# One-core layer of a pairwise long convolution and a gated feed-forward block: rows and stores on two queues, and ScalarE normalising three steps' rows

**Trace summary.** How to read it: one execution, slowest core, us unless ns; L and a number is a source line. 1 busy time by engine, 2 the same in 40 slices (tenths; PEclk the granted TensorE clock), 3 DMA queues, 4 the chain that set the end, 5 groups by cost and what they waited for, 6 DMA issues and landing times.

```text
span 745.4 us, 9223 instructions
## 1 busy us (share of the span) xinstructions
PE 722.3 (97%) x3342; PEld 590.0 (79%) x3342; DVE 409.1 (55%) x517; ACT 242.6 (33%) x687; POOL 237.3 (32%) x198
## 2 busy tenths in 40 slices
PE   8996999999999999999999999999999999999996
PEld 7674788878888878888888888888888888888884
DVE  3879687675675644747455564756544532222222
ACT  3555544444344332333233232332332111111110
POOL 3424243422442424442344233532441111211210
PEclk9999999999999999999999999999999999999999
DMA  4342676675756956754555555645544455455522
GB/s 148 107 128 68 204 276 224 199 262 209 247 183 208 307 206 225 231 181 135 192 193 187 205 194 156 230 137 170 194 180 169 170 198 197 173 213 219 224 76 56
DMA packets 55053, 139.43 MB, mean 187 GB/s; under 512 B 7552, under 2 KB 27008, under 8 KB 46816
## 3 DMA queue, kind: packets, MB, share of 16 engines
q1 hardware_dynamic: 50304, 113.60, 45.4%
q10 hardware_dynamic: 4704, 25.23, 8.8%
HBM read 109.25 MB, written 29.56 MB: 186 GB/s over the span
## 4 chain that ended last, share of the span: by engine, by line
PE 87%; DVE 4%; issue 3%; SPq 2%; ACT 2%; DMA 1%; POOL 1%; POOLq 0%; DVEq 0%; ACTq 0%
PE ps L960 46%; PE ps L981 22%; PE ps L911 11%; PE ps L863 5%; PE ps L899 3%; DMA toep<-kpad 1%; DVE oT L712 1%; DVE xn L741 1%; DVE prod L690 0%; DVE prod L694 0%; SPq L422 0%; SPq L359 0%; SPq L349 0%; SPq L415 0%; DVE acc L785 0%
## 5 line engine op out<-in xcount | busy, mean ns | idle before, releaser
L960 PE MATMUL ps<-hT_hi,gu_hi 128*128 128x512 f32 x512 | 213.3, 417 | 0.0
L504 POOL TENSOR_TENSOR a_lo<-a_full,a_hi 128x512 fp32r<-128x512 f32 x64 | 82.8, 1293 | 373.8 <-ACT a_hi L602 373.8
L960 PE MATMUL ps<-hT_hi,gu_lo 128*128 128x512 f32 x512 | 200.5, 392 | 0.0
L960 PE MATMUL ps<-hT_lo,gu_hi 128*128 128x512 f32 x512 | 199.8, 390 | 0.0
L785 DVE TENSOR_TENSOR acc<-ps,acc 128x512 f32<-128x512 f32 x128 | 88.0, 688 | 102.9 <-PE ps L981 102.9
L776 DVE TENSOR_TENSOR a_full<-ps,a_full 128x512 f32<-128x512 f32 x64 | 44.2, 691 | 164.3 <-PE ps L960 164.3
L960 PEld LDWEIGHTS ps<-hT_hi,gu_lo 128*128 128x128 f32 x512 | 96.1, 188 | 20.8
L960 PEld LDWEIGHTS ps<-hT_lo,gu_hi 128*128 128x128 f32 x512 | 96.3, 188 | 20.4
L960 PEld LDWEIGHTS ps<-hT_hi,gu_hi 128*128 128x128 f32 x512 | 96.2, 188 | 20.4 <-DVE hT_lo L763 0.2
L981 PE MATMUL ps<-d_hi,a_hi 128*128 128x512 f32 x256 | 105.1, 411 | 1.4 <-POOL a_lo L504 1.4
L543 ACT ACTIVATE ysb<-ps 128x256 f32<-128x256 f32 x128 | 49.8, 389 | 158.0 <-PE ps L911 126.3
(11 more groups left out here) (61 smaller groups left out, 754.6 us busy)
## 6 DMA issues: line engine op xcount, KB each, us to landing
gu_hi<-gu_parts SPq DMA_DIRECT2D x24, 1024.0 KB, 6.5
gu_lo<-gu_parts SPq DMA_DIRECT2D x24, 1024.0 KB, 8.9
d_hi<-d_parts SPq DMA_DIRECT2D x24, 512.0 KB, 3.5
d_lo<-d_parts SPq DMA_DIRECT2D x24, 512.0 KB, 4.5
wnat<-in_L_ffn_w_gate_up SPq DMA_DIRECT2D x32, 256.0 KB, 3.4
gu_parts<-gu_hi ACTq DMA_DIRECT2D x8, 1024.0 KB, 3.9
gu_parts<-gu_lo ACTq DMA_DIRECT2D x8, 1024.0 KB, 6.8
toep<-kpad SPq DMA_DIRECT2D x22, 192.0 KB, 2.9
```

The source lines that it names most:

```text
L504: nc.gpsimd.tensor_tensor(lo, a_full[:, c, 0:columns(p)], hi.bitcast(F32), ALU.subtract).then_inc(a_split, 1)
L960: ins = nc.tensor.matmul(ps[:, UP_BANK if up else GATE_BANK, 0:columns(p)], w_gu[w % 2][a][:, at:at + P], hT_cols(b, steps[0], 0, columns( ...
```

**Starting point.**

- median of 3 runs: 747.94 us (747.74 to 748.52)
- the profiled execution's own time: 747.16 us
- its span: 745.4 us
- TensorE matmul busy: 722.3 us (97%)
- VectorE busy: 409.1 us (55%)
- ScalarE busy: 242.6 us (33%)
- GpSimd busy: 237.3 us (32%)
- mean granted clock of TensorE: 1.000 of full speed
- queues' mean rate: 187 GB/s

**Reference program.**

```python
def xattn(k, v, q, ssm_kernel, D, head_dim):          # k = v = ctx, q = layernorm(x)
    kv = jnp.einsum('bhil,bhjl->bijhl', k_, v_)
    y = irfft(rfft(kv, n=2 * L) * rfft(ssm_kernel, n=2 * L), n=2 * L)[..., :L]
    out = y + kv * D[None, None, None, :, None]
    out = jnp.einsum('bijhl,bhil->bjhl', out, q_)
def ffn(h):
    gate, up = jnp.split(jnp.einsum('bsh,oh->bso', h, w_gate_up), 2, axis=-1)
    return jnp.einsum('bsi,hi->bsh', silu(gate) * up, w_down)
x = x + xattn(ctx, ctx, layernorm(x), ssm_kernel, D, 8)
x = x + ffn(layernorm(x))
```

**Change tried.** At the start the kernel row and half of the first step's ctx rows stay on or move to SyncE's queue; the skip, the other half and the first x rows go to ScalarE's, the x rows in one transfer for each block. The second step's rows are loaded with one transfer for each block. The first Toeplitz matrix comes in two halves, and the first two convolutions wait for one half only. VectorE instead of GpSimd forms the first head's pair products; the second step's statistics are taken before the first slot. The convolutions of the heads before the short form use four PSUM banks instead of two. TensorE's filler matmuls are 8 and 6 instead of 10 and 28. The queries of steps 1 and 2 and the hidden rows of step 0 are normalised by ScalarE (scale and bias), with the bias formed by GpSimd. In two slots of the feed-forward part the transposes of new hidden rows come behind the second up projection. In the last slot the down projection does its first half for all four blocks before its second, in four banks, and the last stores are shared by both queues: the blocks of the last step but one in one transfer each.

```diff
...
+        def y_bank(g, j):
+            return (Y_BANK, Y_BANK + 1, D_BANK, D_BANK + 1)[j]
+        def d_bank(p, i):
+            return D_BANK + (i % 2 if p < len(PASSES) - 1 else i - blocks_to[p])
...
+        def multiply_pairs(eng, g):
+            c = head_view(cT, g % STEP_HEADS, CW)
+            o = kv[g % 2][:, :].rearrange("p (a w) -> p a w", w=PAIRS)
+            od = o[:, :, 0:DIAG * HD].rearrange("p a (d i) -> p a d i", i=HD)
+            step_a = STEP_HEADS * CW
+            eng.tensor_tensor(od, _pattern(c, [(step_a, JB), (0, DIAG), (1, HD)]),
+                              _pattern(c, [(step_a, JB), (1, DIAG), (1, HD)]), ALU.mult)
+            eng.tensor_tensor(o[:, :, DIAG * HD:PAIRS], c[:, :, 0:DIAG], c[:, :, DIAG:2 * DIAG],
+                              ALU.mult).then_inc(kv_ready, 1)
+        def scalar_query(n):
+            return n in (1, 2)
+        def scalar_hidden(n):
+            return n == 0
...
+        def closing_behind(s):
+            return closing(s) if s - LAG < GROUPS else None
+        def closing_ahead(s):
+            return closing(s) if s - LAG >= GROUPS else None
...
-            return n if n < STEPS and s % STEP_HEADS == (1 if n < ACC_STEPS else 2) else None
+            return n if 1 < n < STEPS and s % STEP_HEADS == (1 if n < ACC_STEPS else 2) else None
...
+                    if n == 1:
+                        sp.dma_start(cnat[:, bb, :], block_rows(ctx, n, bb)).then_inc(c_loaded[bb], 16)
+                        continue
...
+                    if n == 1:
+                        sp.dma_start(acc_of(n, bb), block_rows(x, n, bb)).then_inc(x_loaded[bb], 16)
+                        continue
...
-            for bb in range(BB):
-                for b in range(BLOCK_BATCHES):
-                    sp.dma_start(batch_of(cnat[:, bb, :], b), batch_rows(ctx, 0, bb, b)).then_inc(c_loaded[bb], 16)
+            sp.dma_start(k_loaded, ssm_kernel).then_inc(kp_loaded, 16)
+            for b in range(BLOCK_BATCHES):
+                sp.dma_start(batch_of(cnat[:, 0, :], b), batch_rows(ctx, 0, 0, b)).then_inc(c_loaded[0], 16)
             sp.wait_ge(kp_ready, 2)
             sp.dma_start(kpad[:, 0:KROW], kp[:, 0:KROW]).then_inc(kpad_written, 16)
             sp.wait_ge(kpad_written, 16)
-            load_toep(0)
-            for bb in range(BB):
-                for b in range(BLOCK_BATCHES):
-                    sp.dma_start(batch_of(acc_of(0, bb), b), batch_rows(x, 0, bb, b)).then_inc(x_loaded[bb], 16)
+            sp.dma_start(toep[0][:, 2 * P:L], toeplitz(0, 2 * P, 2 * P)).then_inc(toep_near, 16)
+            sp.dma_start(toep[0][:, 0:2 * P], toeplitz(0, 0, 2 * P)).then_inc(toep_loaded[0], 16)
             load_toep(1)
...
-                    second = n % TILE_STEPS if end[n] < len(PASSES) - 1 else 0
-                    if end[n] == p - 1 - second:
+                    second = n % TILE_STEPS
+                    if end[n] == p - 1 - second and end[n] < len(PASSES) - 1:
                         store_step(n)
                     if end[n] == p - 1 - 2 * second and n + ACC_STEPS < STEPS:
                         load_x(n + ACC_STEPS)
-            sp.wait_ge(stored, ROW_INC * STEPS * BB)
+            sp.wait_ge(added, blocks_to[-1] - 3)
+            sp.dma_start(block_rows(out, STEPS - 2, 0), acc_of(STEPS - 2, 0)).then_inc(stored, 16)
+            sp.wait_ge(added, blocks_to[-1] - 1)
+            for b in range(BLOCK_BATCHES):
+                sp.dma_start(batch_rows(out, STEPS - 1, 0, b), batch_of(acc_of(STEPS - 1, 0), b)).then_inc(stored, 16)
+            sp.wait_ge(stored, ROW_INC * (STEPS - TILE_STEPS) * BB + 2 * (16 + ROW_INC))
...
+                if g == 1:
+                    pool.wait_ge(q_normed, BB)
                 if g > 1:
...
+                multiply_pairs(nc.gpsimd, g)
...
+                share = scalar_query(count - 1) if lo else scalar_hidden(count - 1)
+                powered, part = (x_powered, 1) if lo else (h_powered, 0)
                 nc.gpsimd.tensor_tensor(rstd[:, lo:lo + BB], vareps[:, lo:lo + BB], minus_half[:, lo:lo + BB],
-                                        ALU.pow).then_inc(done, 1)
+                                        ALU.pow).then_inc(powered if share else done, 1)
+                if share:
+                    pool.wait_ge(powered, count if part == 0 else count - 1)
+                    nc.gpsimd.tensor_tensor(share_of_mean[:, lo:lo + BB], less_mean[:, lo:lo + BB], rstd[:, lo:lo + BB],
+                                            ALU.mult).then_inc(done, 1)
...
-            pair_products(0)
...
-                    bank, done = (0, 0, 1, 0)[j], (1, 3, 5, 6)[j]
+                    bank, done = Y_BANK + (0, 0, 1, 0)[j], (1, 3, 5, 6)[j]
                 else:
-                    bank, done = j % 2, j + 1
+                    bank, done = y_bank(g, j), j + 1
...
+            def normalise(block, out, lo, bb, done):
+                at = lo + bb
+                nc.scalar.activation(out, block, ACT.Identity, bias=share_of_mean[:, at:at + 1],
+                                     scale=rstd[:, at:at + 1]).then_inc(done, 1)
...
+            def normalise_query(n):
+                act.wait_ge(x_rstd, n + 1)
+                for bb in range(BB):
+                    if n > 1:
+                        act.wait_ge(t_ready, t_done("h", n - 2, bb))
+                    else:
+                        act.wait_ge(t_ready, t_done("q", n - 1, bb))
+                    normalise(acc_of(n, bb).rearrange("p (j x) -> p j x", j=LB),
+                              _pattern(xn[:, bb, :], [(P, LB), (-1, P)], P - 1), BB, bb, q_normed)
+            def normalise_hidden(n):
+                act.wait_ge(h_rstd, n + 1)
+                for bb in range(BB):
+                    act.wait_ge(t_ready, t_done("q", min(n + 1, STEPS - 1), bb))
+                    normalise(acc_of(n, bb), xn[:, bb, :], 0, bb, h_normed)
...
-            act.dma_start(k_loaded, ssm_kernel).then_inc(kp_loaded, 16)
             act.dma_start(dcol, skip.rearrange("(h o) -> h o", o=1)).then_inc(kp_loaded, 16)
+            for b in range(BLOCK_BATCHES):
+                act.dma_start(batch_of(cnat[:, 1, :], b), batch_rows(ctx, 0, 1, b)).then_inc(c_loaded[1], 16)
+            for bb in range(BB):
+                act.dma_start(acc_of(0, bb), block_rows(x, 0, bb)).then_inc(x_loaded[bb], 16)
...
+                if context_of(s) is not None and scalar_query(context_of(s)):
+                    normalise_query(context_of(s))
+                if post_of(s - 1) is not None and scalar_hidden(post_of(s - 1)):
+                    normalise_hidden(post_of(s - 1))
...
-                    round_h(closing(s))
+                if closing_ahead(s) is not None:
+                    round_h(closing_ahead(s))
                 if p is not None:
                     round_a(p, 1)
+                if closing_behind(s) is not None:
+                    round_h(closing_behind(s))
+            act.wait_ge(added, blocks_to[-1] - 2)
+            act.dma_start(block_rows(out, STEPS - 2, 1), acc_of(STEPS - 2, 1)).then_inc(stored, 16)
+            act.wait_ge(added, blocks_to[-1])
+            for b in range(BLOCK_BATCHES):
+                act.dma_start(batch_rows(out, STEPS - 1, 1, b), batch_of(acc_of(STEPS - 1, 1), b)).then_inc(stored, 16)
...
+                if scalar_query(n):
+                    nc.vector.tensor_scalar(less_mean[:, BB:2 * BB], meanvar[:, BB:2 * BB, 0], -1.0, None, ALU.mult)
...
             def normalise_query(n):
+                if scalar_query(n):
+                    return
...
             def normalise_hidden(n):
+                if scalar_hidden(n):
+                    return
...
+                nc.vector.tensor_tensor(to, ps[:, d_bank(p, i), :], to, ALU.add).then_inc(added, 1)
+            nc.vector.memset(oT[:, 0:P], 0.0).then_inc(nothing, 1)
...
                                     ALU.subtract).then_inc(kdiff_ready, 1)
+            dve.wait_ge(c_evac, BB)
+            multiply_pairs(nc.vector, 0)
             query_deviation(0)
             normalise_query(0)
+            dve.wait_ge(q_normed, BB)
+            query_deviation(1)
...
-                if closing(s) is not None:
-                    split_h(closing(s))
+                if closing_ahead(s) is not None:
+                    split_h(closing_ahead(s))
                 if p is not None:
                     multiply(p, 1)
+                if closing_behind(s) is not None:
+                    split_h(closing_behind(s))
...
             def convolve(g, j):
+                if j == 0 and g == 0:
+                    pe.wait_ge(toep_near, 16)
+                elif j == 0 or j == 2 and g == 0:
+                    pe.wait_ge(toep_loaded[g % 2], toep_count(g))
                 if j == 0:
-                    pe.wait_ge(toep_loaded[g % 2], toep_count(g))
                     pe.wait_ge(kv_ready, g + 1)
-                wait(pe, y_evac, y_at[g] + j - 1)
+                wait(pe, y_evac, y_at[g] + j + 1 - LB)
```

(63 more changed lines are left out.)

**Effect.** Change in run time: +0.78%.

| | before | changed |
|---|---|---|
| median | 748.15 us (747.74 to 748.52) | 754.27 us (752.50 to 754.80) |
| ratio | | 1.0078, 95% interval 1.0059 to 1.0096 |
| span of the profiled execution | 745.4 us | 752.7 us |
| first matmul of the passes | 84.26 us | 91.08 us |
| end of the last addition | 740.32 us | 743.01 us |

A forecast was written before the change was run, and what follows sets the result against it. The prediction took TensorE to bound the kernel, with time to regain only in the head and end: 3.6, 4.5 and 2.7 us, in sum 10.8 us, from 747.9 to 737.1 us. It forecast 737.0 us, range 732.0 to 742.0 us.

The forecast's parts named there:

- The head gives 3.6 us: Head: x rows issued some 3.6 us earlier on ScalarE's queue bring queries' transposes and first products forward; 3.6 us counted.
- The middle of the head gives 4.5 us: From 25 to 77 us: relieving VectorE and using four banks recovers 4.5 of TensorE's 8.4 us idle.
- both terms of the head: Head: 3.6 us from earlier x rows, and 4.5 us of TensorE's idle time from 25 to 77 us.
- Taking three normalisations off VectorE helps: From 25 to 77 us: VectorE nearly sets the second stretch's pace; three normalisations of 1.0 us each leave it.
- The passes give nothing: Passes: TensorE works without a gap through nearly all, so only head and end can give time back.
- The last pass gives 1.2 us: End: first halves done during TensorE's 1.43 us wait for the last low part save about 1.2 us.
- The stores give 1.5 us: End: four issues (1.9 us) instead of 3.4 us follow the last addition, saving 1.5 us.
- The strongest way to a slower kernel: Passes: ScalarE's waits and late hidden transposes stall them by more than both ends' 6.3 us, say 750 us; slower 0.03.
- the rivals: ScalarE's delayed copies leave only the ends, about 742 us; or stalls in the passes, say 750 us; slower 0.03.

**Why the prediction was wrong.**

**The cause.** The kernel was forecast to take 737.0 us, with a range of 732.0 to 742.0 us, and took 754.27 us, 0.78% more than before. What makes it slower is the whole-block transfer: one transfer that takes 32 rows from each of four batches, used for six loads at the start and two stores at the end. With only these eight split into four transfers of one batch each, and all else of the change kept, the kernel took 739.20 us against 747.71 us before on the same chip (ratio 0.9891); with only the two stores split it took 747.95 us (1.0002). By the ratios the stores cost 5.7 us and the loads 8.3 us (each known to about 1.5 us), 14.0 us in all, against a gain of 8.2 us from the rest of the change. With the loads alone left whole the change comes out even; the stores then make it slower.

**Why such a transfer is slow.** It is spread over few DMA engines. While the changed kernel's queues hold almost nothing else, the 16 DMA engines are busy for 0.26 of the time at 102 GB/s; with the blocks cut into transfers of two batches, of half the size, it was 0.13 at 51 GB/s, and the kernel took 772.89 us. With transfers of one batch, whose outermost extent is the 32 rows, the share was 0.60 at 146 GB/s in the same stretch, from 12.5 to 16.5 us. So the size is not what makes it slow; the rate goes with the number of batches, the outer extent of the transfer: four engines of sixteen, then two. The packet records of the traces bear this out: with whole blocks never fewer than four packets, and for 80% of the time exactly four, are under way from 13 to 16 us; with the halves it is two for 90% of the time from 16 to 27 us. Which engines they are is not shown. The Trainium skill, in "DMA: Bandwidth & Descriptors", section "Why a DMA increments its semaphore by 16 and not by 1", states that a transfer uses the largest number of engines up to 16 that divides the slowest dimension, other than 1, of both patterns, on ScalarE's and SyncE's queues the lowest-numbered ones. For a pattern of 4 x 32 x 512 in DRAM that is four and for 2 x 32 x 512 two (the other side has 128 or 64 partitions); the shares of 0.26 and 0.13 agree. A single transfer for a block that is spread over all engines was not tried.

**How it reached TensorE.** Transfers behind it in the queue wait too: the third head's Toeplitz matrix, 256 KB, landed after 10.3 us (at most 4.7 before, and 5.5 with the transfers split), and the weight blocks issued before it, 256 KB each, after 11.4 us in the median (3.7 before). The wait that ended last was another. The second step's x rows were used at 26.15 us, and as the change had put their statistics ahead of VectorE's first products, these started at 27.27 instead of 19.94 us, and through GpSimd's pair products TensorE stood still for 8.37 us, from 23.9 to 32.25 us. What the earlier place of the statistics costs by itself was not run. After that gap its granted clock averaged 0.54 from 32 to 38 us, and 20 matmuls took 7.72 instead of 5.02 us. In the tail both queues took about 5 us for four issues, which take 1.9 us without whole blocks, and 9.7 instead of 5.1 us lay behind the last addition.

**The steps of the prediction.**

- *The head gives 3.6 us, since the x rows are issued 3.6 us earlier.* This failed, and with the stores' step below it turned the sign: it took the time of issue for the time of landing. They were issued from 3.10 instead of 6.62 us, but the second block landed 9.0 us after its issue, and the queries' transposes came at 15.91 instead of 15.89 us. Even with the transfers split, they came at 14.75 us, only 1.1 us earlier: ScalarE's thirteen issues kept it from its table load until 7.14 us (1.67 before), so its copies and with them the first products, at 10.19 us, were late. The statistics follow them on VectorE at 11.53 us without a wait, so by then the x rows were there. For comparison, ScalarE's table load in the kernel before:

```profile
1.67 1.28 ACT L621 ACT_TABLE_LOAD   x1 [1.67 <-PEq L1069]
```

- *The middle of the head gives 4.5 us.* With the transfers split the passes begin at 79.87 instead of 84.26 us. That is 4.4 us for both terms of the head together, for which 8.1 us were counted, and this trace is of that kernel's fastest execution. The waits for ScalarE's copies of the sums (2.2 us in four before) are gone. A cost was missed: 20 matmuls from 57.55 us took 6.71 us, where those of the same stage took 5.10 us before, as TensorE's clock fell. As changed the passes begin at 91.08 us.
- *Taking three normalisations off VectorE helps.* With the transfers split it made no measurable difference which engine normalises, 739.20 against 739.61 us, with overlapping ranges. A high busy share of VectorE in that stretch did not make it the engine to relieve.
- *The passes give nothing.* They give 2.8 us, which was missed. Two waits of TensorE go, where new hidden rows were transposed (at 167.04 and 262.47 us before); the change puts these transposes behind the second up projection, where one wait of 0.5 us is left. With all normalising on VectorE again the two waits stayed away, so it is not ScalarE's share that removed them; the new place was not run alone. The waits from 90 us to the end, of the kernel before and then from 92 us of the changed one:

```profile
PE ps L863 <- DVE d_lo L768: 2.9, 2, 1.5
PE ps L981 <- POOL a_lo L504: 1.4, 1, 1.4
```

```profile
PE ps L1080 <- DVE hT_lo L871: 0.5, 1, 0.5
```

- *The last pass gives 1.2 us.* This held. The last matmul ahead of the last down projection, before and changed:

```profile
732.04 0.39 PE L981 MATMUL ps<-d_hi,a_lo 128*128 128x512 f32 x1
```

```profile
736.06 0.39 PE L1101 MATMUL ps<-d_hi,a_lo 128*128 128x512 f32 x1
```

  From the first matmul of the passes to this one it is 647.78 us before and 644.98 us changed, the 2.8 us above; from this one to the last addition's end it is 8.28 and 6.95 us, 1.3 us less.
- *The stores give 1.5 us.* With all stores by batch on two queues, 4.0 us lie behind the last addition, 1.1 us less than the 5.1 us before. As changed this failed: it is 4.6 us more, as the four issues counted at 1.9 us took 5.23 and 4.87 us behind a whole-block store.
- *The strongest way to a slower kernel.* It was put down to ScalarE's waits and late transposes, at 750 us. With the transfers split neither is seen to cost that, and the layout of the transfers was not among the rivals. The mistake was to price a transfer by the number of its issues, and to let 8 transfers take the place of 32 without asking how the bytes are spread.

With the transfers split the gain is 9.6 us by the spans of the traces and 8.2 us by the ratio, not far from the 10.8 us counted. That is in part luck: 2.8 us of it come from the passes, which were not in the sum, and the head gave about half of its 8.1 us.

**What to carry to other kernels.**

Before several transfers are merged into one, look at the outermost extent of both patterns: fewer issues of 0.46 us each are worth nothing if the merged one has an extent of 4 and moves at a quarter of the engines, and everything behind it on its queue waits too. Price a transfer by when it lands and not by when it is issued, and read the DMA share beside the rate: a flat low share while transfers are pending, as 0.26 here, is a sign that they are spread over few engines. Work that is moved ahead in an engine's fixed order makes all that follows wait for its input, so its input has to be sure to be there.

**What the runs showed of the hardware.**

- The slow queue also slows the issue. In the tail four issues of 64 KB each took 5.23 us on SyncE's queue and 4.87 us on ScalarE's behind a whole-block store, and 1.83 and 1.87 us where all stores were of one batch each.
- TensorE's clock fell behind two short waits in one kernel and not in another. In the kernel with the split transfers TensorE waits 1.73 us for weights and 1.61 us for copied rows; the 20 matmuls behind them took 6.71 us, and the granted clock averages 0.66 from 57 to 62 us. In the kernel before the same two waits are 1.36 and 1.52 us, the 20 matmuls took 5.10 us, and the clock there is 1.00. The waits, the matmuls and a window of the split kernel, and then of the one before:

```profile
53.49 1.23 PE L977 MATMUL ps<-ident,cnat 128*128 128x128 f32 x8 [1.73 <-DVE gu_lo L873]
56.33 1.39 PE L977 MATMUL ps<-ident,xn 128*128 128x128 f32 x8 [1.61 <-ACT cT L622]
57.55 6.71 PE L1016 MATMUL ps<-kv,toep 128*128 128x288 f32 x20
...
57.00:62.00 5.00, 4.91 (x16) 3.72 (x17) 4.93 (x11) 3.85 (x10) 1.34 (x3) 0.66 0.00 0
```

```profile
57.29 1.23 PE L863 MATMUL ps<-ident,cnat 128*128 128x128 f32 x8 [1.36 <-DVE gu_lo L768]
60.04 1.39 PE L863 MATMUL ps<-ident,xn 128*128 128x128 f32 x8 [1.52 <-ACT cT L563]
61.27 5.10 PE L899 MATMUL ps<-kv,toep 128*128 128x288 f32 x20
...
60.00:64.00 4.00, 3.82 (x19) 2.93 (x20) 3.97 (x9) 3.14 (x10) 0.69 (x1) 1.00 0.00 0
```

  The changed kernel and its three other variants show the same as the split one: 5.79 to 7.02 us for these 20 matmuls. What decides that one falls to 1.2 GHz and the other not stays open.
